# Cross-attention with value blocks packed per quarter of the heads, a turned raw result, and router constants set later

**Trace summary.** How to read it: one execution, slowest core, us unless ns; L and a number is a source line. 1 busy time by engine, 2 the same in 40 slices (tenths; PEclk the granted TensorE clock), 3 DMA queues, 4 the chain that set the end, 5 groups by cost and what they waited for, 6 DMA issues and landing times.

```text
span 235.1 us, 5330 instructions
## 1 busy us (share of the span) xinstructions
PE 197.0 (84%) x1515; PEld 166.0 (71%) x1518; DVE 151.9 (65%) x496; ACT 101.0 (43%) x209; POOL 101.4 (43%) x147
## 2 busy tenths in 40 slices
PE   7894799999998999999744939999999999999200
PEld 2452488878876887778732319999999999999200
DVE  3699949798889788998856603545555455554135
ACT  2511456677866786578563102333333333333000
POOL 8269101000207840782177782454545444444400
PEclk9999569999999999999985785999999999999855
DMA  3607995000001100110011412122222222220088
GB/s 102 179 0 316 285 336 149 1 3 0 3 1 41 42 0 3 38 39 3 1 53 44 141 42 54 52 72 67 64 66 62 68 62 68 57 58 5 3 273 263
DMA packets 20133, 18.31 MB, mean 78 GB/s; under 512 B 3207, under 2 KB 16576, under 8 KB 20111
## 3 DMA queue, kind: packets, MB, share of 16 engines
q1 hardware_dynamic: 16687, 13.91, 20.3%
q0 software_dynamic: 2272, 3.75, 5.0%
q10 hardware_dynamic: 1152, 0.37, 0.6%
HBM read 10.54 MB, written 8.43 MB: 81 GB/s over the span
## 4 chain that ended last, share of the span: by engine, by line
PE 58%; DVE 21%; ACT 7%; DMA 5%; issue 4%; POOL 2%; SPq 1%; POOLq 0%; DVEq 0%; ACTq 0%
PE ps_s L938 15%; PE ps_av L812 11%; PE ps_av L947 8%; PE ps_o L947 7%; PE ps_t L803 5%; DVE sc L1075 4%; DVE mx L1071 4%; DMA pair_sb<-pairs 3%; ACT ex L658 3%; PE ps_s L779 2%; PE ps_s L715 2%; PE ps_t L929 2%; ACT xn_sb L564 2%; POOL slots L473 2%; PE ps_o L791 1%
## 5 line engine op out<-in xcount | busy, mean ns | idle before, releaser
L520 POOL DMA_INDIRECT pairs<-yg,xg x39 | 38.2, 980 | 40.6 <-DVE yg L1219 39.5
L694 ACT ACTIVATE hT<-ps_s 128x512 f32<-128x512 f32 x39 | 23.3, 597 | 58.7 <-PE ps_s L938 58.7
L473 POOL DMA_INDIRECT slots<-rows,slot x32 | 31.6, 987 | 32.8 <-DVE slot L1137 24.6
L938 PE MATMUL ps_s<-xgT,w_now 128*128 128x128 f32 x312 | 43.2, 283 | 0.0
L812 PE MATMUL ps_av<-vbd,exT 128*128 128x99 f32 x320 | 40.3, 280 | 0.0
L812 PEld LDWEIGHTS ps_av<-vbd,exT 128*128 128x128 f32 x320 | 39.2, 199 | 1.4 <-issue 1.4
L938 PEld LDWEIGHTS ps_s<-xgT,w_now 128*128 128x128 f32 x312 | 39.6, 199 | 0.1
L1212 DVE COPY w_now<-w_sb 128x512 f32 x39 | 17.4, 447 | 19.5 <-issue 15.8
L1071 DVE TENSOR_REDUCE mx<-ps_s 128x8 f32<-128x616 f32 x32 | 25.4, 793 | 2.9 <-PE ps_s L779 2.5
L1075 DVE TENSOR_TENSOR sc<-ps_s,mx 128x616 f32<-128x616 f32 x32 | 25.6, 800 | 1.1
L658 ACT ACTIVATE ex<-sc 128x1232 f32<-128x1232 f32 x16 | 19.7, 1229 | 14.4 <-DVE sc L1075 14.2
(11 more groups left out here) (162 smaller groups left out, 242.5 us busy)
## 6 DMA issues: line engine op xcount, KB each, us to landing
xg<-slots SPq DMA_DIRECT2D x39, 65.0 KB, 1.8
pairs<-zeros SPq DMA_DIRECT2D x4, 512.0 KB, 4.4
w_sb<-in_L_ffn_w SPq DMA_DIRECT2D x1, 2048.0 KB, 11.2
pair_sb<-pairs SPq DMA_DIRECT2D x3, 512.0 KB, 5.0
x_sb<-in_x SPq DMA_DIRECT2D x4, 256.0 KB, 6.3
out<-out_sb SPq DMA_DIRECT2D x3, 256.0 KB, 3.0
pairs<-yg,xg POOLq DMA_INDIRECT x39, 2.2
slots<-rows,slot POOLq DMA_INDIRECT x32, 2.3
```

Of the source, the lines that this page charges most:

```text
L473: pool.indirect_dma_start(slots, bass.IndirectOffsetOnAxis(ap=slot[k][:, t, c:c + 1], axis=0), rows[:, t, :], None, bounds_check=ROWS - 1, ...
L520: pool.indirect_dma_start(pairs, bass.IndirectOffsetOnAxis(ap=xg[:, u, D + 1:D + 2].bitcast(U32), axis=0), yg[:, u % 4, :], None, bounds_c ...
L694: act.activation(hT[:, u % 2, :], ps_h[u % 2], ACT.Gelu).then_inc(h_used, 1)
L938: m = pe.matmul(ps_h[par][:, P * c:P * (c + 1)], w1_now[:, par, P * c:P * (c + 1)], xgT[:, par, :], start=True, stop=True)
```

**Starting point.**

| what | value |
|---|---|
| median of three runs | 235.99 us (234.66 to 236.23) |
| the profiled execution's own time, and its span | 236.83 us, span 235.1 us |
| TensorE busy | 197.0 us, 84% |
| VectorE busy | 151.9 us, 65% |
| ScalarE busy | 101.0 us, 43% |
| GpSimd busy | 101.4 us, 43% |
| 160 chunk transposes (line 803) | 25.0 us, 289 ns each |
| 48 copies of turned chunks (line 546) | 24.0 us, 513 ns each |
| 32 subtractions (line 1075) | 25.6 us, 800 ns each |

**Computes.**

```python
def xattn(query, key, value, mask, ...):         # query: layernorm(x), 4x512x128; key = value: ctx, 4x77x128
    scores = jnp.einsum('bhqd,bhkd->bhqk', q, k) / np.sqrt(DH)
    scores = jnp.where(mask, -jnp.inf, scores)
    w = jax.nn.softmax(scores, axis=-1)
    attn = jnp.einsum('bhqk,bhkd->bhqd', w, v)
    return attn.transpose(0, 2, 1, 3).reshape(b, nq, H * DH) @ Wo + bo
def ffn(x, router_w, router_b, w1, w2):          # x: layernorm
    probs = jax.nn.softmax(x @ router_w + router_b, axis=-1)
    top_v, top_i = jax.lax.top_k(probs, 2)
    gates = jnp.sum(jax.nn.one_hot(top_i, E + 1) * top_v[..., None], axis=-2)
    h = jax.nn.gelu(jnp.einsum('btd,edf->ebtf', x, w1), approximate=False)
    y = jnp.einsum('ebtf,efd->ebtd', h, w2)
    return jnp.einsum('bte,ebtd->btd', gates[..., :E], y) + gates[..., E:] * x
x = x + xattn(layernorm(x), ctx, ctx, mask, ...)
return x + ffn(layernorm(x), ...)
```

**Modification.** The ten chunks of 128 columns become three of 103 columns in each of the four quarters of the heads: twelve transposes, in three banks of four. The value blocks are 103x32, the sums of weights get blocks of their own, and a product writes 32 partitions, so that the result comes out turned (head dimension by token): 24 products of 128 columns. Its raw 256 columns are copied by ScalarE and turned back by two transposes before VectorE divides; the last two tiles are divided in the turned form. VectorE takes the maxima in two halves, and subtracts them in one operation over 1232 columns. The chain behind the products is one tile longer. The router's constants and the statistics of the last batch are made after tiles 3 and 2, and the ranks and slots of a batch come later: those of batch n-2 in the first tile of batch n, and those of the third batch behind the products of the last tile.

```diff
-    NCH = -(-HK // P)
+    NP = 3
+    PC = -(-GK // NP)
...
 # VectorE
-            for b in range(1, B):
+            for b in range(1, B - 1):
                 stats1(b)
-            dve.tensor_copy(iota9[:, :], iota9i[:, :])
-            dve.memset(zero8[:, :], 0.0)
-            dve.tensor_copy(thr[:, :], thr_i[:, :])
-            dve.tensor_copy(jot[:, :], jot_i[:, :])
...
+            def router_constants():
+                dve.wait_ge(consts, 14)
+                dve.wait_ge(ld_small, 16 * 4)
+                dve.tensor_copy(iota9[:, :], iota9i[:, :])
...
-            def less_max(kind, n, t):
+            def maxima(i):
                 for half in range(2):
                     dve.wait_ge(s_full, i * 2 + half + 1)
                     s = ps_s[:, 2 * half:2 * half + 2, 0:GK].rearrange("p g (h k) -> p g h k", k=NK)
...
+                    m = dve.tensor_reduce(mx[:, i % 2, 8 * half:8 * half + 8].rearrange("p (g h) -> p g h", g=2), s,
+                                          AX.X, ALU.max)
+                link(m)
+            def less_max(i):
+                if i >= 2:
+                    dve.wait_ge(ex_ready, i - 1)
+                s = ps_s[:, :, 0:GK].rearrange("p g (h k) -> p g h k", k=NK)
+                dve.tensor_tensor(sc[:, i % 2, :].rearrange("p (g h k) -> p g h k", g=G, k=NK), s,
+                                  mx[:, i % 2, :].rearrange("p (g h) -> p g h", g=G).unsqueeze(3)
+                                  .to_broadcast([P, G, HG, NK]), ALU.subtract).then_inc(s_used, 1)
...
             batches(dve, step)
-            residual(NT - 2, 2).then_inc(stats_ready, 1)
+            residual(NT - 3)
+            stats2(NT - 3)
+            place(B - 2)
+            residual(NT - 2)
+            stats2(NT - 2).then_inc(stats_ready, 1)
             refine2(B - 1)
-            weigh(NT - 1, 1)
+            weigh_alone(NT - 1)
...
 # ScalarE
+            def raw_out(i):
+                act.wait_ge(av_full, i + 1)
+                act.copy(raw[:, i % 2, :], ps_av[:, 0:2 * P]).then_inc(raw_ready, 1)
...
 # TensorE
-                    for c in range(*PIECES[p]):
-                        v = vflat[:, bass.ds((b * NCH + c) * VC, VC)]
-                        m = pe.matmul(ps_av[:, (DH + 1) * head0[c]:(DH + 1) * head0[c] + VC],
-                                      exT[:, par, P * c:P * (c + 1)], v, start=c == 0, stop=c == NCH - 1,
-                                      skip_group_check=True)
...
+            def raw_t(i):
+                pe.wait_ge(raw_ready, i + 1)
+                if i % TT == 0 and i > 0:
+                    pe.wait_ge(x2_ready, i)
+                for h in range(2):
+                    m = pe.transpose(ps_o[:, P * (h + 1):P * (h + 2)], raw[:, i % 2, P * h:P * (h + 1)], ident[:, :])
+                m.then_inc(raw_full, 1)
...
+            def transposes(i, p):
+                number, bank = fill("T", i, p)
+                begin_fill(number)
+                for g in range(G):
+                    at = GK * g + PC * p
+                    m = pe.transpose(ps_t[bank][0:PC, P * g:P * (g + 1)], ex[:, i % 2, at:at + PC], ident[:, :])
+                m.then_inc(t_full, 1)
+            def products(i, p):
+                b = i // TT
+                pe.wait_ge(t_used, fill("T", i, p)[0] + 1)
+                for g in range(G):
+                    pe.matmul(ps_av[GD * g:GD * (g + 1), 0:P], vst[0:PC, p, b * G + g, :],
+                              exT[0:PC, i % 2, p, P * g:P * (g + 1)], start=p == 0, stop=p == NP - 1,
+                              skip_group_check=True)
+                for g in range(G):
+                    m = pe.matmul(ps_av[GD * g:GD * (g + 1), P:2 * P], sst[0:PC, p, b, :],
+                                  exT[0:PC, i % 2, p, P * g:P * (g + 1)], start=False, stop=p == NP - 1,
+                                  skip_group_check=True)
+                return m
...
             batches(pe, step)
+            project(NT - 3)
+            pe.wait_ge(ex_ready, NT)
+            for p in range(NP):
+                transposes(NT - 1, p)
+            pe.wait_ge(av_ready, NT - 1)
+            for p in range(NP - 1):
+                products(NT - 1, p)
+            products(NT - 1, NP - 1).then_inc(av_full, 1)
+            ranks(B - 2)
+            project(NT - 2)
+            project(NT - 1)
```

More of the change, by code:

```diff
@@ L45, in build @@
     HK = H * NK
-    NCH = -(-HK // P)
-    HKP = NCH * P
     G = 4
@@ L63, in build @@
     assert D == P and S % P == 0 and H * DH == D
[L64 to L69, removed]
+    GD = HG * DH
+    assert GD == 32 and PC <= P and NP * PC - GK < HKP - HK
+    assert all(PC * p // NK >= p and (PC * (p + 1) - 1) // NK <= p + 1 or p == NP - 1 for p in range(NP))
     es = ExitStack()
@@ L89, in build @@
         kbd = sb("kbd", [P, HG, NK])
[L92 to L97, removed]
+        vst = sb("vst", [P, NP, B * G, GD])
+        sst = sb("sst", [P, NP, B, GD])
+        v_sb = sb("v_sb", [NK, B * G, GD])
+        repeat = sb("repeat", [NK, NP * PC])
+        headrow = sb("headrow", [P, NP, HG])
+        headcols = sb("headcols", [P, NP, HG, DH])
         hm16 = sb("hm16", [P, H])
@@ L116, in build @@
         ex = sb("ex", [P, 2, HKP])
-        exT = sb("exT", [P, 2, HKP])
+        exT = sb("exT", [P, 2, NP, G * P])
         mx = sb("mx", [P, 2, H])
+        avT = sb("avT", [P, 2, P])
+        raw = sb("raw", [P, 2, 2 * P])
+        inv = sb("inv", [P, H])
         av = sb("av", [P, 2, D])
-        avT = sb("avT", [P, 2, P])
-        rsum = sb("rsum", [P, H])
+        rsum = sb("rsum", [P, P])
         st1 = sb("st1", [P, NT, 6])
@@ L235, in build, with add_fills, fill @@
         block = es.enter_context(nc.Block())
[L239 to L260, removed]
+        PRE_XN, PRE_Q = B, B + 1
+        FILLS = {}
+        def add_fills(*names):
+            for name in names:
+                FILLS[name] = B + 2 + len(FILLS)
+        for n in range(B):
+            for t in range(TT):
+                if t == 3 and n >= 1:
+                    add_fills(("x2n", n - 1, 0), ("x2n", n - 1, 1))
+                if n * TT + t >= 1:
+                    add_fills(*[("T", n * TT + t - 1, p) for p in range(NP)])
+                if t == 0 and n >= 2:
+                    add_fills(("rk", n - 2))
+                if t == 1 and n < B - 1:
+                    add_fills(("xn", n + 1))
+                if t == 3 and n < B - 1:
+                    add_fills(("q", n + 1))
+                if t == 3 and n >= 1:
+                    add_fills(("lg", n - 1))
+        add_fills(*[("T", NT - 1, p) for p in range(NP)])
+        add_fills(("rk", B - 2))
+        add_fills(("x2n", B - 1, 0), ("x2n", B - 1, 1), ("lg", B - 1), ("rk", B - 1))
+        add_fills(("x2n", B, 0), ("lg", B), ("rk", B))
+        def fill(*name):
+            return FILLS[name], FILLS[name] % 2
         def part(r):
@@ L278, in x2n_fills @@
         def x2n_fills(r):
[L280 to L287, removed]
+            tiles = list(part(r)[1])
+            return [(h, tiles[2 * h:2 * h + 2]) for h in range(-(-len(tiles) // 2))]
         def slots_of(r):
@@ L597, in _, with ex_t, attn_t @@
             store_q(PRE_Q, PRE_Q % 2)
[L598 to L602, removed]
-                act.wait_ge(at_full, i + 1)
[L605 to L612, removed]
+            act.wait_ge(stats1_ready, B - 1)
+            seeds(seed1[:, TT:NT - TT], mv1[:, TT:NT - TT, 1], 2, seed1_ready)
+            def ex_t(i):
+                for p in range(NP):
+                    number, bank = fill("T", i, p)
+                    copy_fill(number, exT[0:PC, i % 2, p, :], ps_t[bank][0:PC, :])
+            def raw_out(i):
+                act.wait_ge(av_full, i + 1)
+                act.copy(raw[:, i % 2, :], ps_av[:, 0:2 * P]).then_inc(raw_ready, 1)
+            def attn_t(i):
+                act.wait_ge(at_full, i + 1)
+                act.copy(avT[:, i % 2, :], ps_o[:, 3 * P:4 * P]).then_inc(at_used, 1)
             def x2n_t(r):
-                for key, tiles in x2n_fills(r):
-                    number, bank = fill(stage(r), r + 1, key)
+                for h, tiles in x2n_fills(r):
+                    number, bank = fill("x2n", r, h)
                     copy_fill(number, x2nT[:, P * tiles[0]:P * (tiles[-1] + 1)], ps_t[bank][:, 0:P * len(tiles)])
             def logits_out(r):
-                number, bank = router_fill(r, "lg")
+                number, bank = fill("lg", r)
                 ts, _ = slots_of(r)
@@ L637, in step @@
                 i = n * TT + t
-                if t == 2 and kind != "last":
-                    number, bank = fill(kind, n, FILLS["xn"])
+                if i >= 1:
+                    ex_t(i - 1)
+                if i >= 2:
+                    attn_t(i - 2)
+                if t == 0 and n >= 2:
+                    router_exp(n - 2)
+                    ranks_out(n - 2)
+                if t == 1 and kind != "last":
+                    number, bank = fill("xn", n + 1)
```

(146 more changed lines are left out.)

171 lines of the change are left out of this document (65 added, 106 removed).

**Predicted.** The prediction took TensorE to bound attention's middle and GpSimd's scatters to set the end. It summed 236 - 6.5 (start) - 4 (pace) + 4 (end) to about 229.5 us, range 223 to 237.

**Effect.** New time over old: 1.0367, so slower.

The kernel with the change takes 244.23 us (median of four runs, 243.5 to 245.89) beside 236.11 us for the kernel before in the same runs: a ratio of 1.0367, with a 95% interval of 1.0299 to 1.0434. It is slower by 3.7%; 229.5 us was predicted, and the time lies outside the range.

A forecast was written before the change was run, and what follows sets the result against it.

The forecast's parts named there:

- The start: Before the first maximum: with the last batch's statistics and constants moved away, about 6.5 us gained, as little as 4.
- the end: After the last products: the third batch's slots come later, so GpSimd's sixteen scatters start later; 4 us lost.
- The pace: Attention's middle, hanging mostly on TensorE: overlapping products, 0.2 to 0.3 us less per tile, about 4 us over 15 tiles.
- the way to a slower kernel: Products on different column quarters do not overlap; attention grows by 45 us, time about 275 us; slower by over 1%: 0.12.

**Why the prediction was wrong.**

**Main cause.** The change made the kernel slower by 8.1 us (ratio 1.0367, 1.0299 to 1.0434) because attention between its first maximum and its last product grew from 94.96 to 103.67 us, and that is mainly the order on VectorE, not the work. The start gained 6.8 us and the end lost 4.9 us, near the 6.5 and 4 that I had counted. The change put three operations that wait for other engines in front of the maxima and the subtraction that every tile's exponentials and the next tile's scores hang on. With all three waits taken away (the statistics of a batch's fourth tile made without waiting for its projection, and so of other data; the logits ahead of the products; the division behind the subtraction) attention took 96.05 us and the kernel 0.9966 (0.9922 to 1.001) of the time before, with every product and transpose of the change still in place. The two large steps were the division's and the projection's. Moving the division, on top of the other two edits, brought attention from 99.57 to 96.05 us, and the ratio from 1.0164 to 0.9966. The wait for the projection was worth 3.3 us (103.67 to 100.35); the logits brought 0.8 in the trace, which the times do not tell from nothing.

How the division does this can be read from its place. Ahead of the subtraction of tile i stands the division of tile i-2, which needs the raw result turned by TensorE; TensorE turns it behind the transposes of tile i-1, and these need the exponentials of tile i-1, which need the subtraction of tile i-1. Each subtraction thus stands behind a trip through ScalarE and TensorE that began with the one before. In a fourth tile the trip shows as 1.06 us between the maxima and the reciprocal. With the other two waits away VectorE waited for the turned result 8 times, 5.4 us in all, and with the division behind the subtraction not once. When the subtraction was cut into halves, the scores came 0.7 us earlier and the 1.06 us became 1.76: nothing gained. The table of groups does not show the link, since neither TensorE nor VectorE is fuller than before.

**The start: right.** I counted 6.5 us for the constants and statistics moved away from the first maximum; it came at 16.39 us instead of 23.20, 6.8 us earlier. TensorE's granted clock rose with it, from 0.77 to 0.89 between 15 and 30 us and from 0.65 to 1.00 between 30 and 35 us. Little of the moved work comes back later: the constants, which took from 18.27 to 23.17 us before, took 0.9 us at 38 us (the last section shows what they stood beside before). Behind them, after the fourth tile, the normalization of the last batch waited 1.6 us for ScalarE, in front of the next maxima.

**The pace: the step that failed.** I took the time of a tile from TensorE's work, because the chain before hung on TensorE, and counted 0.2 to 0.3 us less per tile, 4 us in all; attention grew by 8.7 us instead. Two things were wrong. The saving was hardly there: the products did overlap on the quarters of the array as I had said (1.6 us for 24, where I had said 1.5 to 2.1), but the transposes and the turning of the raw result gave back 0.65 us, where I had put 0.4. And the work no longer set the pace. With a third of the products left out attention took 103.66 us beside 103.67; a tile under a lower clock hid about 2 us there, of the 7.0 us spared, and at full clock a tile got only 0.05 us faster. A term for the order was missing from the sum: I had priced each operation that VectorE was given or spared, and asked of none what it waits for and what stands behind it. The trace of before has the hint, since there the division waited 6.3 us in all for products, but stood behind the subtraction.

That the products overlap I had read from the score products, four of which took 0.73 us together. Those have 32 input and 128 output partitions each, the new products 103 input and 32 output: the first are split by the rows of the array, the second by its columns. So that row did not show what I took from it, and as far as it goes the overlap came out right by luck. On the overlap of products the Trainium skill's page "TensorE: Matmul & The Clock Gate" (section "Why this matters for your kernels") says that outputs put in separate groups of 32 partitions let small products run at once, and gives a factor of 2.38 for three of them with 512 columns. The trace agrees that they overlap: four products of 128 columns on four such groups took 0.22 us together where they followed one another, as one 128x99 product did before; the factor itself no run here measures.

**The end: right in its direction, incomplete in its mechanism.** I counted 4 us for the third batch's slots that come behind the last products, with GpSimd's sixteen scatters as the only bound; the stretch from the last products to the last scatter grew by 4.9 us. The first scatter did come late, at 122.24 us, 2.2 us behind the products instead of 1.9 ahead, which is 4.1 of the 4.9 us. But the ninth also waited 0.92 us for the last batch's rows. VectorE does the choice of experts of the third batch, its slots, and the normalization of the last batch's first three tiles around or behind the last products; this normalization ended 0.4 us ahead of the end of the last products before, and 3.5 us behind it after. So the last batch is late too. With the end put in another order the last scatter came 1.3 us earlier, together with the ninth, where the first came 0.85 us earlier.

**What I named as the way to a slower kernel** was that products on different column quarters do not overlap. They do; it came out slower by another way, which I had not among my rivals.

**What is left open.** Taking the three waits away gave back 7.6 of the 8.7 us in attention. The remaining 1.1 us was not taken apart. The move of the division took the projection, ScalarE's copy of the turned tile and most residual sums along; no run separates them. Each stretch of attention is read from one trace of its kernel. The three waits were taken away in one order only, and their shares could be other in another. Of the 4.9 us at the end, 1.3 us was shown by the reordering to be the order there; the rest was read from the trace alone.

**What to carry to other kernels.**

When a change adds a step between two engines, look in the order of each engine's program at what stands behind the operation that waits: a wait costs what is behind it, not what it is. Put the operations that another tile hangs on (here the maxima and the subtraction) first, and let what serves only an older tile (division, residual sum, router) follow. If work is taken from the engine that seemed to be the bottleneck, leave out more of it in a trial run, and compare stretches at the same granted clock: when the time hardly moves, that work does not set the pace, and the waits in front of the operations that every tile needs are the next place to look.

**What the runs showed of the hardware.**

Four of VectorE's small operations took six to eight times as long beside GpSimd's additions as alone. In the kernel before, three casts and a copy of 9 to 39 columns took 1.22, 1.25, 1.23 and 1.00 us while GpSimd made four additions over 128x512 (18.19 to 23.13 us); others between them took 0.15 us and less. After the change the same four took 0.15, 0.18, 0.16 and 0.17 us, with nothing running on GpSimd. One of them, in VectorE's timeline after the change:

```profile
38.15 0.18 DVE L1065 CAST jot<-jot_i 128x39 f32<-128x39 int32 x1
```

After the change the additions lie between 16.54 and 21.49 us. The two maxima and the subtraction there, which read the matmul accumulators, were not slowed (1.47 and 1.44 us), but the two small operations that followed them took 1.05 and 1.18 us, where the same lines took 0.17 and 0.16 us later. That the one engine holds up the other is read from where they fall together; no run separates it.

The reciprocal over 128x128 elements in the matmul accumulators took 0.96 and 0.95 us (115.80 us and 123.46 us in VectorE's timeline after the change), where the multiplication of the same shape took 0.29 and the reciprocal of 128x16 took 0.26. Dividing the last two tiles in the turned form spares six transposes and four copies, and puts both of these reciprocals on the chain that ended last.
